# Attention masking moved from TensorE to GpSimd, and two query segments taken in one pass for half of the heads

## The chip, the cores and the metric

One Trainium2 chip, 8 cores, one program per core with no exchange between them. A core has TensorE (PE; its weight loads are listed as PEld), VectorE (DVE), ScalarE (ACT), GpSimd (POOL), SyncE (SP, which only starts transfers) and 16 DMA engines. Each engine runs its own list of instructions in order and waits on semaphores for the others. The metric is the device time of the slowest core, in microseconds.

## What is computed

A transformer layer on 2048 tokens of width 128: a layer norm, causal attention with 16 heads of width 8, a residual, a second layer norm, and a feed-forward part whose weights and inputs are rounded blockwise to FP4.

```python
q = x @ Wq.T; k, v = split(x @ Wkv.T, 2)        # 16 heads, dh = 8, N = 2048
sim = where(causal_mask, -max, (q * dh**-0.5) @ k.T)
e = exp(sim - max(sim)); out = (e @ v) / (sum(e) + eps); x = x + out @ Wo.T
h = silu(fp4(ln(x)) @ fp4(w_gate).T) * (fp4(ln(x)) @ fp4(w_up).T)
x = x + fp4(h) @ fp4(w_down).T
```

## The kernel before

Each core takes every eighth token as a query, 256 in all, in two **segments** s of 128 (segment 0 the early tokens, which see 8 key tiles of 128 keys; segment 1 the late ones, which see 16). Every core projects all keys and values itself. The 16 heads go in four **quads** g of 4 heads. A pair (s, g) is a **unit**; the list `UNITS` holds them, segment 0 first, and the 8 units are worked one after the other, overlapping.

A unit has these steps, each a tuple in the kernel's lists:

- `score`: queries on partitions, 512 keys on columns, in one bank of PSUM (5 banks for segment 0, 13 for segment 1, 72 in all). Four matmuls of 32 output rows fill a bank side by side (L1079), four more add a mask where the bank is on the diagonal (L1084). DVE reduces each bank to row maxima (L944, L946).
- `max`, `max_T`: DVE and then four small POOL instructions (L817 to L823) turn a unit's maxima into three bf16 parts; PE and ACT put them into the query operand, so that the next product gives score minus maximum.
- `prob`: for one key tile kt, the same scores transposed, keys on partitions (L1098): 8 matmuls for 4 heads. On the diagonal, key tile kt sees only the newest 128-16·kt' queries (kt' counts from the segment's first diagonal tile), and within them the 16 oldest columns per head are partly masked: 4 matmuls add `prob_mask` (L1103). ACT takes the exponential from PSUM into the fp32 ring `probs` of 12 slots (L854).
- `pv`: 4 heads' products of `V1` (8 columns and a column of ones) with those probabilities (L1121); each fp32 product is two matmul records, so 8 per key tile. They accumulate over key tiles in the bank `ACC_BANK`.
- `acc`, `out_T`: ACT copies the sum (L861), PE transposes it (L1154), DVE divides (L991 to L996) into `attn`.

After the four quads of a segment m come `attn_T`, `out_proj`, `f_stats`, `f_rstd` (POOL), `f_norm`, the FP4 rounding in 9 `quant` steps (steps 6 to 8 of the weights and of segment 0 on POOL, L714 to L718; the rest on DVE), `f_T`, `gate_up`, again `quant`, `h_T`, `down_0`, `down` and the store. `warm` steps are matmuls on the identity (L1048) that keep TensorE busy.

`make_orders()` decides the order on every engine ahead of time: it simulates the engines with fixed costs (`stages`), what each step needs (`needs`), a rank per kind of step (`rank`) and the banks (at most 2 hold scores, at most 5 hold probabilities). The program then issues that order unchanged. So a change of the costs or of the list of steps moves work on all engines.

Of the kernel before, what the change touches and what calls it, by code (L numbers as in the profile page):

```python
# [76 lines left out]
UNITS = [(s, g) for s in range(SEGS) for g in range(QUADS)]  # L77
# [41 lines left out]
def prob_subs(s, kt):  # L119

    return range(max(s * SUBS // SEGS, kt), (s + 1) * SUBS // SEGS)


def prob_width(s, kt):

    return SUB * len(prob_subs(s, kt))


def key_tiles(s):
    return (s + 1) * KEY_TILES // SEGS  # L130


def on_diagonal(s, kt):
    return kt >= s * KEY_TILES // SEGS
# [5 lines left out]
START = {"pe": 6.6, "act": 1.0, "vec": 4.3, "pool": 2.7, "sp": 0.7, "dma": 0.9}  # L140
LATENCY = 0.2
# [48 lines left out]
def stages(step):  # L190
# [6 lines left out]
    if kind in ("prob", "pv"):  # L197
        u, kt = a
        n = prob_width(UNITS[u][0], kt)
# [34 lines left out]
def needs(step, eng):  # L234
# [34 lines left out]
    if kind == "prob":  # L269
        u, kt = a  # L270
        if eng == "pe":
            return after("max_T", u)
        i = PROBS.index((u, kt))
        return after("pv", *PROBS[i - P_RING]) if i >= P_RING else []
    if kind == "pv":
        u, kt = a
        c = kt // TILES
        return (after("prob", u, kt) + after("proj_v", c) + after("counts", c) +
                (after("acc", u - 1) if kt == 0 and u > 0 else []))
    if kind == "acc":  # L280
# [34 lines left out]
PROBS = [(u, kt) for u, (s, _) in enumerate(UNITS) for kt in range(key_tiles(s))]  # L315


def all_steps():
# [7 lines left out]
    steps += [(kind, *p) for kind in ("prob", "pv") for p in PROBS]  # L326
    steps += [(kind, u) for kind in ("max", "max_T", "acc", "out_T") for u in range(len(UNITS))]
# [15 lines left out]

def rank(step):
# [30 lines left out]
def make_orders():  # L375
# [13 lines left out]
    fixed = [[("prob", *p) for p in PROBS], [("pv", *p) for p in PROBS]]  # L389
# [77 lines left out]
def bass_preln_attention_fp4_ffn(nc, x_keys, x_own, w_attn, w_gate_up, w_down, out):  # L467
# [21 lines left out]
    with ExitStack() as ctx:  # L489
# [22 lines left out]
        prob_mask = sb("prob_mask", [P, QUAD * SUB], BF16)  # L512
# [13 lines left out]
        units = len(UNITS)  # L526
# [50 lines left out]
        prob_filled, prob_done = sem("prob_filled"), sem("prob_done")  # L577
# [172 lines left out]
        def _(pool):  # L750
            chain = [0]

            def link(ins):
# [8 lines left out]
            c = link(nc.gpsimd.memset(prob_mask[:], 0.0))  # L762
# [480 lines left out]
```

## Time and profile before

| | |
|---|---|
| median of 3 runs | 124.48 us (122.47 to 124.92) |
| the profiled execution | 124.78 us |
| its span, first to last instruction, slowest core (core 3) | 122.9 us |
| spans of the 8 cores | 118.8 to 122.9 us |
| PE, PEld busy | 87%, 72% (2770 matmuls) |
| DVE, ACT, POOL busy | 74%, 56%, 35% |

The busy shares in 40 slices of 3.07 us of core 3, in tenths (9 is 90% or more), with the clock that TensorE was granted:

```profile
PE   3999999699999958888997998988797589999952
DVE  4789999389898967787998899779474036949600
ACT  4953584553386865555995886779689232120220
POOL 7568192775675200100020020022485805000440
PEclk9999999999999999999999999999999955899995
```

The first 8 slices are norms, projections and transfers, slices 9 to 32 attention, the rest the feed-forward part. A view of stretches gives, for each stretch, how long every engine was busy in it and how many instructions began. The chain of waits follows the end of the run back through what released what. "issue" there is time in which an engine waited for nothing that the profile records.

### The profile page before, as it was taken

To read this page: it belongs to the slowest core of one execution; us is meant where nothing else is said; L and a number is where in the kernel's file an instruction comes from. 1 tells how busy PE (TensorE), PEld (TensorE's weight loads), DVE (VectorE), ACT (ScalarE), POOL (GpSimd) and SP (SyncE) were. 2 spreads that over 40 slices of the span, in tenths; PEclk is the share of its full clock that TensorE was granted. 3 is DMA by queue.
4 is the path that set the end of the run, shared out by engine and by line. 5 is a ranking of instruction groups with operands and counts; after the bars stand their busy time and mean duration, and the time that the engine had idled before them with its cause. 6 is when DMAs were issued, how large, how long until landed. Compare 5 with 4: busy or idle time off the path is not lost.

```text
span 122.9 us, 6332 instructions; the slowest of 8 cores (118.8 to 122.9 us)
## 1 busy us (share of the span) xinstructions
PE 107.1 (87%) x2770; PEld 88.8 (72%) x2770; DVE 90.6 (74%) x287; ACT 69.1 (56%) x151; POOL 42.7 (35%) x104
## 2 busy tenths in 40 slices
PE   3999999699999958888997998988797589999952
PEld 3999698455798736745796786877577479999841
DVE  4789999389898967787998899779474036949600
ACT  4953584553386865555995886779689232120220
POOL 7568192775675200100020020022485805000440
PEclk9999999999999999999999999999999955899995
DMA  2993858767200000000000000000000000000000
GB/s 55 234 287 82 234 157 253 178 198 209 59 5 5 5 3 5 5 5 0 5 5 5 5 0 8 5 8 0 5 5 5 5 0 0 5 0 0 5 21 21
DMA packets 5166, 6.45 MB, mean 52 GB/s; under 512 B 635, under 2 KB 4219, under 8 KB 5139
## 3 DMA queue, kind: packets, MB, share of 16 engines
q1 hardware_dynamic: 4563, 4.74, 13.9%
q0 software_dynamic: 288, 0.79, 2.3%
q10 hardware_dynamic: 288, 0.52, 1.8%
q8 instruction: 22, 0.36, 1.2%
q14 instruction: 5, 0.04, 0.1%
HBM read 1.98 MB, written 0.13 MB: 17 GB/s over the span
## 4 chain that ended last, share of the span: by engine, by line
PE 73%; issue 8%; DVE 5%; DMA 3%; POOL 3%; ACT 2%; SPq 2%; POOLq 0%; ACTq 0%
PE ps L1121 14%; PE ps L1048 14%; PE ps L1079 13%; PE ps L1098 13%; DMA KP<-parts 3%; PE ps L1174 3%; PE ps L1141 3%; PE ps L1084 3%; SPq L742 2%; PE ps L1103 2%; PE ps L1154 2%; PE ps L1189 1%; ACT probs L854 1%; PE ps L1150 1%; PE ps L1135 1%
## 5 line engine op out<-in xcount | busy, mean ns | idle before, releaser
L854 ACT ACTIVATE probs<-ps 128x512 f32<-128x512 f32 (+3 forms) x96 | 40.7, 483 | 13.9 <-PE ps L1103 8.8
L944 DVE TENSOR_REDUCE part_max<-ps 128x1 f32<-128x512 f32 x64 | 40.7, 684 | 8.1 <-PE ps L1084 5.4
L1098 PE MATMUL ps<-QP,KP 128*32 128x256 bf16 (+7 forms) x768 | 33.5, 242 | 1.5 <-issue 0.9
L1079 PE MATMUL ps<-KP,QP 128*32 128x512 bf16 (+1 forms) x320 | 31.9, 360 | 2.8 <-issue 1.7
L1121 PE MATMUL ps<-probs,V 128*9 128x128 f32 (+7 forms) x768 | 32.2, 242 | 2.1 <-ACT probs L854 1.6
L1048 PE MATMUL ps<-ident_b 128*128 128x128 bf16 x370 | 27.0, 236 | 2.0 <-POOL ident_b L767 2.0
L1048 PEld LDWEIGHTS ps<-ident_b 128*128 128x128 bf16 x370 | 25.2, 108 | 3.9 <-POOL ident_b L767 2.0
L1098 PEld LDWEIGHTS ps<-QP,KP 128*32 128x32 bf16 x768 | 21.5, 96 | 4.9 <-ACT probs L854 1.9
L1121 PEld LDWEIGHTS ps<-probs,V 128*9 128x9 f32 x768 | 19.2, 90 | 5.7 <-ACT probs L854 1.8
L1103 PE MATMUL ps<-prob_mask,ident_b 128*32 128x64 bf16 x256 | 16.3, 192 | 1.3 <-issue 1.3
L817 POOL CAST neg_parts<-neg_max 128x4 bf16<-128x4 f32 x8 | 1.5, 187 | 42.2 <-DVE neg_max L952 42.2
L1079 PEld LDWEIGHTS ps<-KP,QP 128*32 128x32 bf16 x320 | 10.9, 96 | 4.6 <-issue 3.6
L714 POOL TENSOR_TENSOR q_a<-q_a,q_m 88x256 f32<-88x256 f32 (+2 forms) x10 | 5.7, 582 | 15.9 <-DVE q_m L712 15.9
L1103 PEld LDWEIGHTS ps<-prob_mask,ident_b 128*32 128x32 bf16 x256 | 9.8, 96 | 1.4 <-issue 1.4
L1084 PE MATMUL ps<-strip_mask,ident_b 128*32 128x256 bf16 x128 | 9.9, 273 | 0.8 <-issue 0.8
L904 ACT CAST QP<-ps 3x512 bf16<-3x512 f32 x8 | 4.6, 578 | 5.1 <-PE ps L1150 4.8
L946 DVE TENSOR_REDUCE part_max<-ps 128x2 f32<-128x512 f32 x8 | 5.5, 691 | 1.7 <-PE ps L1084 1.6
L917 ACT COPY hq_T<-ps 88x256 f32<-88x256 f32 x4 | 1.4, 368 | 8.0 <-PE ps L1181 7.9
L716 POOL TENSOR_TENSOR q_a<-q_a,q_m 88x256 f32<-88x256 f32 (+2 forms) x10 | 5.7, 578 | 0.2
L1084 PEld LDWEIGHTS ps<-strip_mask,ident_b 128*32 128x32 bf16 x128 | 4.4, 96 | 1.8 <-issue 1.8
L784 POOL TENSOR_TENSOR rstd<-var_eps,minus_half 128x4 f32<-128x4 f32 (+1 forms) x5 | 5.0, 1001 | 0.4
L991 DVE TENSOR_SCALAR den<-ps 128x4 f32<-128x4 f32 x8 | 1.2, 154 | 5.1 <-PE ps L1154 5.1
(109 smaller groups left out, 150.6 us busy)
## 6 DMA issues: line engine op xcount, KB each, us to landing
KP<-parts SPq DMA_DIRECT2D x19, 128.0 KB, 3.0
x_sb<-x_keys SPq DMA_DIRECT2D x3, 256.0 KB, 6.5
QP<-parts SPq DMA_DIRECT2D x5, 128.0 KB, 2.7
KP<-parts POOLq DMA_DIRECT2D x5, 128.0 KB, 2.8
wgu_in<-w_gate_up SPq DMA_DIRECT2D x1, 352.0 KB
wa<-w_attn ACTq DMA_DIRECT2D x1, 256.5 KB, 3.9
x_sb<-x_keys ACTq DMA_DIRECT2D x1, 256.0 KB, 6.0
wd_in<-w_down SPq DMA_DIRECT2D x1, 176.0 KB
```

Source lines behind the costliest of these rows:

```text
L714: ins = unit.tensor_tensor(a, a, m, ALU.add)
L716: ins = unit.tensor_tensor(a, a, m, ALU.subtract)
L784: nc.gpsimd.tensor_tensor(rstd[:, k, 0:t], var_eps[:, k, 0:t], minus_half[:, 0:t], ALU.pow).then_inc(rstd_done, 1)
L854: nc.scalar.activation(probs[:, i % P_RING, 0:n], ps[:, bank_of[step], 0:n], ACT.Exp).then_inc(prob_done, 1)
L944: ins = nc.vector.tensor_reduce(part_max[:, u, r, slot:slot + 1], filled_bank, AX_X, ALU.max)
L946: ins = nc.vector.tensor_reduce(part_max[:, u, 0:GROUPS:2, slot], filled_bank.rearrange("p (a w) -> p a w", w=w), AX_X, ALU.max)
L1048: pe.matmul(ps[:, ACC_BANK, P:2 * P], ident_b[:], ident_b[:], start=True, stop=True, skip_group_check=True)
L1079: mm = pe.matmul(ps[GROUP * h:GROUP * (h + 1), slot, col:col + w], QP[:, 2 * g + k, head, sub * SUB:(sub + 2) * SUB], KP[:, 2 * g + k, k0: ...
L1084: mm = pe.matmul(ps[GROUP * h:GROUP * (h + 1), slot, col - STRIP:col], ident_b[:, 0:GROUP], strip_mask[:], start=False, stop=True, skip_gr ...
L1098: mm = pe.matmul(tile[c:c + GROUP, k * w:(k + 1) * w], KP[:, 2 * g + k, kt * P + c:kt * P + c + GROUP], QP[:, 2 * g + k, :, subs.start * S ...
L1103: mm = pe.matmul(tile[c:c + GROUP].rearrange("p (h i) -> p h i", h=QUAD)[:, :, 0:SUB], ident_b[:, c:c + GROUP], prob_mask[:].rearrange("p ...
L1121: mm = pe.matmul(ps[GROUP * h:GROUP * h + DH + 1, ACC_BANK, P - n:P], V1[:, kt, g * QUAD + h, :], probs[:, i % P_RING, h * n:(h + 1) * n], ...
```

## The change

It does four things.

1. The mask matmuls (L1103, 4 on each of 64 diagonal steps) and `prob_mask` are gone. POOL zeroes the masked entries of `probs` after the exponential with an AFFINE_SELECT, and `pv` waits for that (`prob_masked`) on the diagonal.
2. The loop is no longer over 8 units but over 6 **runs**. In quads 1 and 2 a run takes both segments at once: 256-16·kt queries at key tile kt. Where four heads of it do not fit in a bank (kt 0 to 7) a `prob` step holds two heads, and the key tile has two such steps. Its `pv` is one step of 4 products of up to 256 columns. Since such a run is on the diagonal at all 16 key tiles, each of its 24 `prob` steps is masked. `acc`, `out_T` and the division take both segments together.
3. The runs are ordered so that segment 1 of quad 0 comes third; the last one is segment 1 of quad 3. `score` and `max` stay by unit, in the new order of units.
4. The planner's cost of `prob` and `pv` becomes the larger of streaming time and 16 ns per instruction; `prob` gets a POOL stage of 0.25 us.

```diff
-UNITS = [(s, g) for s in range(SEGS) for g in range(QUADS)]
+RUNS = [((0,), 0), ((0,), 3), ((1,), 0), ((0, 1), 1), ((0, 1), 2), ((1,), 3)]
+UNITS = [(s, g) for segs, g in RUNS for s in segs]
...
+def heads_at_once(run, kt):
+
+    return QUAD if QUAD * prob_width(run, kt) <= CHUNK else QUAD // 2
...
+ISSUE_EACH = 0.016
...
-        if kind == "pv":
-            return ("pe", 0.01 + n * 0.00167),
-        return ("pe", 0.01 + 4 * n / 2400 + 0.04 * on_diagonal(UNITS[u][0], kt)), ("act", 0.08 + 4 * n / 1200)
+    if kind == "pv":
+        return ("pe", max(QUAD * prob_width(*a) / 2400, 4 * QUAD * ISSUE_EACH)),
+    if kind == "prob":
+        run, kt, _ = a
+        heads, n = heads_at_once(run, kt), prob_width(run, kt)
+        on_pe = ("pe", max(heads * n / 2400, 4 * heads * ISSUE_EACH))
+        return (on_pe, ("act", 0.08 + heads * n / 1200)) + ((("pool", 0.25),) if on_diagonal(run, kt) else ())
...
+                if kind == "prob":
+
+                    run, kt, _ = a
+                    i, heads, n = prob_no[step], heads_at_once(run, kt), prob_width(run, kt)
+                    newest = probs[:, i % P_RING, 0:heads * n].rearrange("p (h i) -> p h i", h=heads)[:, :, 0:SUB]
+                    pool.wait_ge(prob_done, i + 1)
+                    nc.gpsimd.affine_select(out=newest, in_=newest, compare_op=ALU.is_ge, fill=0.0, base=CORES - 1,
+                                            pattern=[[0, heads], [CORES, SUB]],
+                                            channel_multiplier=-1).then_inc(prob_masked, 1)
...
-                    if on_diagonal(s, kt):
-                        for c in range(0, P, GROUP):
-                            mm = pe.matmul(tile[c:c + GROUP].rearrange("p (h i) -> p h i", h=QUAD)[:, :, 0:SUB],
-                                           ident_b[:, c:c + GROUP], prob_mask[:].rearrange("p (h i) -> p h i", h=QUAD),
-                                           start=False, stop=True, skip_group_check=True)
...
                     for h in range(QUAD):
-                        mm = pe.matmul(ps[GROUP * h:GROUP * h + DH + 1, ACC_BANK, P - n:P], V1[:, kt, g * QUAD + h, :],
-                                       probs[:, i % P_RING, h * n:(h + 1) * n], start=(kt == 0),
-                                       stop=(kt == key_tiles(s) - 1), skip_group_check=True)
+                        source = "prob", run, kt, h // heads * heads
+                        i, rows = prob_no[source], GROUP * h
+                        if h % heads == 0:
+                            if on_diagonal(run, kt):
+                                pe.wait_ge(prob_masked, mask_no[source] + 1)
+                            else:
+                                pe.wait_ge(prob_done, i + 1)
+                        mm = pe.matmul(ps[rows:rows + DH + 1, ACC_BANK, end - n:end], V1[:, kt, g * QUAD + h, :],
+                                       probs[:, i % P_RING, h % heads * n:(h % heads + 1) * n], start=(kt == 0),
+                                       stop=(kt == key_tiles(run) - 1), skip_group_check=True)
```

**The order on TensorE in the last part of attention.** Before, in the last unit, from its first diagonal key tile: L1098 is `prob`, L1103 the mask, L1121 `pv`.

```order
L1098 MATMUL ps<-QP,KP 32x256 x24
L1103 MATMUL ps<-prob_mask,ident_b 32x4x16 x4
L1154 MATMUL ps<-ident,acc_sb 128x128
L1121 MATMUL ps<-probs,V 9x128 x12
L1098 MATMUL ps<-QP,KP 32x224 x8
L1103 MATMUL ps<-prob_mask,ident_b 32x4x16 x4
L1121 MATMUL ps<-probs,V 9x128 x4
```

Now, at the same place (L1128 is `prob`, L1155 `pv`, L1192 `attn_T` and L1195 `out_proj` of segment 0):

```order
L1188 MATMUL ps<-ident,acc_sb 128x128 x2
L1155 MATMUL ps<-probs,V 9x128 x4
L1128 MATMUL ps<-QP,KP 32x256 x8
L1155 MATMUL ps<-probs,V 9x128 x4
L1128 MATMUL ps<-QP,KP 32x256 x8
L1192 MATMUL ps<-ident,attn 128x128
L1155 MATMUL ps<-probs,V 9x128 x4
L1128 MATMUL ps<-QP,KP 32x224 x8
L1195 MATMUL ps<-wa,attn_T 128x128
```

The mask rows are gone, and segment 0's attention output, complete only with the fifth run, is transposed and projected inside the last run.

**The order on GpSimd after the last maxima.** Before, behind the last `max` (L817 to L823) came the weights' rounding (L714 to L718) and the norm of segment 0 (L827, L829):

```order
L714 TENSOR_TENSOR q_a<-q_a,q_m 88x256
L716 TENSOR_TENSOR q_a<-q_a,q_m 88x256
L827 TENSOR_SCALAR f_var_eps<-f_mean_var 128x1
L829 TENSOR_TENSOR f_rstd<-f_var_eps,minus_half 128x1
L718 TENSOR_TENSOR wgu_in<-q_a,q_scale 88x256
```

Now (L800 is the masking, L735 to L739 the rounding, L852 and L854 the norm):

```order
L735 TENSOR_TENSOR q_a<-q_a,q_m 88x256
L800 AFFINE_SELECT probs<-probs 128x2x16 x13
L737 TENSOR_TENSOR q_a<-q_a,q_m 88x256
L800 AFFINE_SELECT probs<-probs 128x4x16 x7
L800 AFFINE_SELECT probs<-probs 128x64
...
L852 TENSOR_SCALAR f_var_eps<-f_mean_var 128x1
L854 TENSOR_TENSOR f_rstd<-f_var_eps,minus_half 128x1
L800 AFFINE_SELECT probs<-probs 128x4x16 x7
L800 AFFINE_SELECT probs<-probs 128x64
```

The masks share the queue with rounding steps that wait for DVE, and the last run's 8 masks stand behind the norm of segment 0.

**The order on DVE at the end.** Before, `gate_up` of segment 0 (L1024, L1027) stood behind segment 1's norm and rounding, and steps 3 to 5 of segment 0's second rounding came last, ahead of the two final additions (L1034):

```order
L716 TENSOR_TENSOR q_a<-q_a,q_m 128x176 x2
L718 TENSOR_TENSOR hg<-q_a,q_scale 128x176 x2
L707 SCALAR_TENSOR_TENSOR q_a<-hg,q_scale 128x176 x2
L710 TENSOR_SCALAR q_m<-q_a 128x176 x2
L712 TENSOR_SCALAR q_m<-q_m 128x176 x2
L1034 TENSOR_TENSOR y_sb<-ps,x 128x128 x2
```

Now `gate_up` of segment 0 (L1052, L1055) stands ahead of segment 1's norm (L1042):

```order
L1038 BN_AGGR f_mean_var<-f_stats 128x2
L1052 SCALAR_TENSOR_TENSOR th<-th,ps 128x176
L1055 SCALAR_TENSOR_TENSOR hg<-th,ps 128x176
L1052 SCALAR_TENSOR_TENSOR th<-th,ps 128x176
L1055 SCALAR_TENSOR_TENSOR hg<-th,ps 128x176
L1042 TENSOR_SCALAR fx<-x,f_mean_var,f_rstd 128x128
```

and the list ends with segment 1's rounding and the additions:

```order
L735 TENSOR_TENSOR q_a<-q_a,q_m 128x176 x2
L737 TENSOR_TENSOR q_a<-q_a,q_m 128x176 x2
L739 TENSOR_TENSOR hg<-q_a,q_scale 128x176 x2
L1062 TENSOR_TENSOR y_sb<-ps,x 128x128 x2
```

Steps 3 to 5 of segment 0's rounding, and so POOL's steps 6 to 8 of it, moved ahead of segment 1's `gate_up`.

## Rows read from the trace of the kernel before

**Rows 1.** Part 1 of the page: busy time, share, instructions of each engine.
```profile
PE 107.1 (87%) x2770; PEld 88.8 (72%) x2770; DVE 90.6 (74%) x287; ACT 69.1 (56%) x151; POOL 42.7 (35%) x104
```
**Rows 2.** Span and mean granted TensorE clock of two cores.
```profile
core 1: 118.8 us, clock 0.981
...
core 3: 122.9 us, clock 0.957
```
**Rows 3.** Stretches of core 3: length, PE, PEld, DVE, ACT, POOL busy (count), clock, DMA.
```profile
23.70:32.00 8.30, 8.30 (x129) 4.83 (x129) 6.90 (x13) 3.09 (x7) 5.52 (x10) 1.00 0.58 164
32.00:80.70 48.70, 43.65 (x1639) 34.75 (x1636) 41.49 (x80) 34.45 (x81) 7.92 (x29) 1.00 0.03 7
80.70:97.30 16.60, 13.59 (x567) 11.79 (x566) 9.91 (x51) 12.17 (x31) 8.95 (x21) 1.00 0.02 5
97.30:122.90 25.60, 21.11 (x214) 19.01 (x213) 12.93 (x65) 4.99 (x15) 5.43 (x12) 0.80 0.02 6
```
**Rows 4.** Chain of waits of core 3, end of attention: start, length, what.
```profile
91.89 0.56 issue
...
94.90 1.27 issue
...
96.38 0.92 PE ps L1121 x51
```
**Rows 5.** Stretches of core 3 between stops of PE, columns as in rows 3.
```profile
88.05:91.85 3.80, 3.27 (x127) 2.78 (x127) 3.05 (x16) 2.28 (x7) 2.99 (x5) 1.00 0.02 4
91.85:96.10 4.25, 2.49 (x130) 2.35 (x128) 1.74 (x14) 3.36 (x10) 2.69 (x9) 1.00 0.01 4
```
**Rows 6.** Part 3 of the page: a DMA queue, its packets, MB, share.
```profile
q8 instruction: 22, 0.36, 1.2%
```
**Rows 7.** Groups by shape, core 3: count, busy us, mean ns, idle before.
```profile
L854 ACT ACTIVATE probs<-ps 128x512 f32<-128x512 f32 x40 | 22.1, 603 | 5.2 <-PE ps L1098 3.8 <-PE ps L1103 0.8
...
L1103 PE MATMUL ps<-prob_mask,ident_b 128*32 128x64 bf16 x256 | 16.3, 192 | 1.3 <-issue 1.3
...
L854 ACT ACTIVATE probs<-ps 128x64 f32<-128x64 f32 x8 | 1.8, 223 | 3.5 <-PE ps L1103 3.5
```
**Rows 8.** Timeline of core 3: start, length of a series, engine, line, shape, count.
```profile
62.06 3.67 DVE L944 TENSOR_REDUCE part_max<-ps 128x1 f32<-128x512 f32 x6
...
78.51 2.13 ACT L854 ACTIVATE probs<-ps 128x512 f32<-128x512 f32 x4 [0.33 <-PE ps L1098]
```
**Rows 9.** Groups by shape on POOL, core 3, columns as in rows 7.
```profile
L714 POOL TENSOR_TENSOR q_a<-q_a,q_m 88x256 f32<-88x256 f32 x4 | 2.9, 729 | 2.4 <-DVE q_m L712 2.4
...
L800 POOL TENSOR_SCALAR V<-V,wa 128x16 f32<-128x16 f32 x1 | 0.4, 431 | 0.1
...
L773 POOL TENSOR_SCALAR_AFFINE_SELECT prob_mask<-prob_mask 128x64 bf16<-128x64 bf16 x1 | 0.3, 261 | 0.0
```
**Rows 10.** Chain of waits of core 1 from the last acc copy, columns as rows 4.
```profile
95.16 0.28 ACT acc_sb L861
...
98.55 0.19 DVE f_mean_var L1010
...
99.76 0.58 DVE fx L1014
...
102.71 0.26 DVE th L1024
...
103.95 0.49 DVE q_scale L700 x2
...
110.83 1.07 POOL q_a L714 x2
...
113.51 0.39 PE ps L1181 x2
...
114.41 2.05 PE ps L1189 x8
```
**Rows 11.** Timeline of core 1: the gate_up products, columns as rows 8.
```profile
98.11 1.43 PE L1174 MATMUL ps<-wgu_T,fxq_T 128*128 128x176 f32 x8 [0.25 <-ACT wgu_T L913]
```

More of the change, by code:

```diff
@@ L116, in bank_chunk, with prob_subs, prob_width, key_tiles @@
     return max((k0 + w - 1) // CHUNK for _, k0, w, _, _ in bank)
[L119 to L134, printed above, removed]
+def prob_subs(run, kt):
+    segs = RUNS[run][0]
+    return range(max(segs[0] * SUBS // SEGS, kt), (segs[-1] + 1) * SUBS // SEGS)
+def prob_width(run, kt):
+    return SUB * len(prob_subs(run, kt))
+def key_tiles(run):
+    return (RUNS[run][0][-1] + 1) * KEY_TILES // SEGS
+def on_diagonal(run, kt):
+    return kt >= RUNS[run][0][0] * KEY_TILES // SEGS
+def heads_at_once(run, kt):
+    return QUAD if QUAD * prob_width(run, kt) <= CHUNK else QUAD // 2
+def run_of(s, g):
+    return next(i for i, (segs, quad) in enumerate(RUNS) if quad == g and s in segs)
 ENGINES = ("pe", "act", "vec", "pool", "sp", "dma")
 START = {"pe": 6.6, "act": 1.0, "vec": 4.3, "pool": 2.7, "sp": 0.7, "dma": 0.9}
+ISSUE_EACH = 0.016
 LATENCY = 0.2
@@ L314 @@
 WARM_STEPS = [(where, i) for where, count in (("start", 64), ("x", 26), ("h", 26)) for i in range(count)]
-PROBS = [(u, kt) for u, (s, _) in enumerate(UNITS) for kt in range(key_tiles(s))]
+PROBS = [(run, kt, h) for run in range(len(RUNS)) for kt in range(key_tiles(run))
+         for h in range(0, QUAD, heads_at_once(run, kt))]
+PRODUCTS_OF = list(dict.fromkeys(p[:2] for p in PROBS))
 def all_steps():
@@ L325, in all_steps @@
     steps += [("score", u, j) for u, (s, _) in enumerate(UNITS) for j in range(len(score_banks(s)))]
-    steps += [(kind, *p) for kind in ("prob", "pv") for p in PROBS]
-    steps += [(kind, u) for kind in ("max", "max_T", "acc", "out_T") for u in range(len(UNITS))]
+    steps += [("prob", *p) for p in PROBS] + [("pv", *p) for p in PRODUCTS_OF]
+    steps += [(kind, u) for kind in ("max", "max_T") for u in range(len(UNITS))]
+    steps += [(kind, run) for kind in ("acc", "out_T") for run in range(len(RUNS))]
     steps += [("quant", job, i) for job in JOBS for i in range(Q_STEPS)]
@@ L341, with first_unit @@
         "pv_lag": -0.43}
+def first_unit(run):
+    segs, g = RUNS[run]
+    return UNITS.index((segs[0], g))
 def rank(step):
@@ L387, in make_orders @@
             before[step, eng] = need
-    fixed = [[("prob", *p) for p in PROBS], [("pv", *p) for p in PROBS]]
+    fixed = [[("prob", *p) for p in PROBS], [("pv", *p) for p in PRODUCTS_OF]]
     for kind in IN_ORDER:
@@ L475, in bass_preln_attention_fp4_ffn @@
     pv_no, shared_no = numbers("pe", "pv"), numbers("pe", *SHARED_USERS)
+    mask_no = numbers("pool", "prob")
     last_score = {s[1]: i + 1 for s, i in score_no.items()}
-    last_pv = {u: pv_no["pv", u, key_tiles(s) - 1] + 1 for u, (s, _) in enumerate(UNITS)}
+    last_pv = {run: pv_no["pv", run, key_tiles(run) - 1] + 1 for run in range(len(RUNS))}
     tanh_no, silu_no = numbers("act", "gate_up"), numbers("vec", "gate_up")
@@ L524, in bass_preln_attention_fp4_ffn @@
         parts = sb("parts", [P, blocks_n, 3, CHUNK], BF16)
-        units = len(UNITS)
+        units, runs = len(UNITS), len(RUNS)
         part_max = sb("part_max", [P, units, GROUPS, PARTS_MAX], F32)
@@ L1087, in _ @@
                 elif kind == "prob":
-                    u, kt = a
-                    s, g = UNITS[u]
-                    subs, w = prob_subs(s, kt), 2 * prob_width(s, kt)
-                    if kt == 0:
-                        wait_drained(pe, ("max_T", u))
-                    tile = ps[:, take(step), 0:2 * w]
-                    for k in range(2):
+                    run, kt, first = a
+                    segs, g = RUNS[run]
+                    subs, heads, w = prob_subs(run, kt), heads_at_once(run, kt), 2 * prob_width(run, kt)
@@ L1106, in _ @@
                     mm.then_inc(prob_filled, 1)
                 elif kind == "pv":
-                    u, kt = a
-                    s, g = UNITS[u]
-                    i, n = prob_no["prob", u, kt], prob_width(s, kt)
-                    pe.wait_ge(prob_done, i + 1)
-                    if g == 0 and kt % TILES == 0:
+                    run, kt = a
+                    segs, g = RUNS[run]
+                    heads, n = heads_at_once(run, kt), prob_width(run, kt)
+                    end = len(segs) * P
```

121 lines of the change are left out of this document (62 added, 59 removed).

## The prediction

> **What bounds the kernel now.** I read the page's busy shares, the cores' spans, the stretches by stage, the chain of waits, the groups by shape, and the order of instructions. TensorE is the busiest engine by far [rows 1]. The cores differ in two things: core 3 spends 25.6 us behind its last acc copy, core 1 only 118.8 - 95.2 = 23.6 us, and core 3's TensorE ran that stretch at a mean granted clock of 0.80 [rows 2, 3, 10]. Core 3 sets the time, so the sum is made on it, with core 1 for the tail at the higher clock.
>
> Attention has two stages. From 23.7 to 80.7 us scores are made; after the last one come only probabilities and value products. In the first stage DVE is busy 41.49 of 48.70 us from 32 us on, TensorE 43.65; in the second TensorE 13.59 of 16.60, ACT 12.17 [rows 3]. So TensorE holds the pace, with DVE close behind in one stage and ACT in the other.
>
> What costs TensorE its time is not columns alone. Adding up columns at 2.4 GHz (four matmuls of 32 output rows side by side) gives 45 us for the first stage's 57 and 11.5 for the second's 16.6. In the second TensorE starts 567 matmuls in 16.6 us, 29.3 ns each, wide or narrow. The chain shows it standing still in the middle of steps without any wait, for 0.56 and 1.27 us, and afterwards running 51 matmuls in 0.92 us [rows 4]. Between such stops lie 127 and 130 matmuls [rows 5], that is about 256 instructions with the weight loads, and the instruction queue moved 0.36 MB in 22 packets, 16 KB each [rows 6]: 5540 instructions of 64 bytes make 21.6 such packets. So I read the stops as waits for the next block of instructions, and a block of 128 matmuls lasts 3.5 to 4.3 us even where its columns need 2.3. Fewer instructions are then worth time, whatever their width.
>
> The Trainium skill's page "Runtime: NRT & Kernel Launch", section "Instruction fetch mechanics", says that instructions come in 16 KiB blocks of 256 and that crossing a boundary is mostly hidden. The block size agrees with this trace; the hiding does not, with 1.27 us at one boundary. If it were hidden everywhere, only columns would count, which is rival 3.
>
> **The change, part by part, on TensorE.** 256 mask matmuls go [rows 7], with them 256 x 64 columns / 4 / 2.4 GHz = 1.7 us of streaming. In the merged quads the 8 first key tiles of both segments share their instructions: 64 `prob` and 64 `pv` matmuls less per quad, 256 in all, columns unchanged. 512 of 2770 matmuls go, 4 blocks of 128. Counted in the order, up to the last score TensorE had 1782 matmuls in 57 us and has 1230 now, with 39.4 us of columns; behind it had 566 and has 593, with 14.8 us of columns. At 29.3 ns for each of the 512 the whole would be 15 us. I don't grant it, since the other engines are near.
>
> **First stage.** DVE now sets it. From 32 us to the last score it was busy 41.49 us [rows 3]. Back to back its reductions come every (3.67 - 0.69) / 5 = 0.60 us [rows 8], against the 0.636 us that they cover on average in a spaced series; with 62 of them there that takes 2 us off, and one output division less (0.5 us) with one more reduction inside (0.7): about 39.6 us at no idle time. It was at 41.49/48.70 = 85% while TensorE held it; I take 93% as a choice between that and 100%: 42.6 us, so the last reduction ends at 74.6, and the last score is issued 1.1 us before, at 73.5 (before: 80.7). Ends: 71 at 100%, 77.5 at 85%. Up to 32 us nothing changes, since transfers and projections set it.
>
> **Second stage.** It has more to do than before, because the merged runs come late. Behind the last score stand 42 exponentials with 15296 columns (before 26 with 9728). Back to back a 512-column one comes every (2.13 - 0.60) / 3 = 0.51 us [rows 8]; from 603 and 223 ns for 512 and 64 columns [rows 7] a column costs 0.85 ns, so 0.076 us is left for each instruction: 42 x 0.076 + 15296 x 0.00085 = 16.2 us. The same sum for before gives 10.2, and with its copies 11.6, against 12.17 busy [rows 3]. With `max_T` 0.6, two `acc` 0.5 and `attn_T` 0.3, ACT needs 17.6 us. TensorE needs 593 x 29.3 ns = 17.4 us, so they are level. I add 0.5 us of idle, and behind the last exponential mask, product and semaphores, 0.7 us.
>
> **GpSimd.** The masking instruction isn't in the trace on `probs`, but its pattern is, on the bf16 mask that the change drops: 128x64 took 261 ns. The other end is the strided fp32 TENSOR_SCALAR 128x16, 431 ns [rows 9]. I take 0.26, the same operation and pattern. 80 of them are 21 us on an engine that was busy 7.92 of 48.70 and 8.95 of 16.60 us. Up to the last score 46 masks (12 us) fit easily. Behind it stand 34 (8.9 us), one `max` (1.1), two weight roundings (2 x 2.1) and one of 1.6, and the norm of segment 0 (0.9): 16.7 of some 19 us, hidden but tight. Two waits stand in this queue. Step 6 of the weights waits for DVE some 4 us behind the last score, with the fifth run's masks behind it; ACT has a backlog of 9 exponentials meanwhile, which covers it, and without that cover it would cost 2 us. And the last 8 masks stand behind `f_rstd` of segment 0, which comes 4.6 us after that run's `acc` (95.16 to 99.76 in the same chain of segment 1 [rows 10]); 8 masks at 0.26 and a product make 7.0 us, against ACT's 6.1 to the same point: 0.9 us more. TensorE's last products are queued behind. Second stage: 17.6 + 0.5 + 0.7 + 0.9 = 19.7 us, and the last `acc` starts at 73.5 + 19.7 = 93.2 us (before 97.3).
>
> **The tail**, on core 1 [rows 10, 11]. (a) `out_proj` of segment 1 stands behind half of `gate_up` 0, 1.43 / 2 = +0.7 us. (b) `gate_up` 0 on DVE, 103.95 - 102.71 = 1.24 us, moves into the hole where DVE waited for `f_rstd`, 98.74 to 99.76: -1.24 + 0.2. (c) Steps 3 to 5 of segment 0 move ahead of segment 1, no change in the sum, but POOL's steps 6 to 8, 110.83 to 113.51, are no longer behind everything: -2.7. (d) A quarter of the 2.05 us of final products more stands before the last one: +0.5. Together -2.5: 23.1 us where core 3 had 25.6. The clock fell there at the lower level for 6.8 us on core 3; I expect the same, as TensorE waits at the same places.
>
> **Sum.** 93.2 + 23.1 = 116.3 us of span against 122.9, and 1.9 us lie around it (124.78 - 122.9), so 118.2; the profiled execution is 0.3 above the median 124.48. I forecast 118 us, 5% less. Its own range is 115 to 120.5.
>
> **Rivals.**
>
> 1. GpSimd becomes the bound. At 0.43 us a mask the second stage has 34 x 0.43 + 7.8 = 22.4 us on POOL: about 3 us more, 121 us. For it: fp32 in place with a stride, which the 261 ns row isn't. Against: 128x128 and 128x64 differ little on this engine. The Trainium skill's "GPSIMD Engine Reference", section "Specifications", says that POOL shares its SBUF ports with VectorE and contends when DVE reads two SBUF inputs; no run here shows it yet, and it would speak for this rival.
> 2. DVE stays at 85% in the first stage, because 2 score banks leave it waiting behind in-order TensorE: the stage ends where it did, and the longer second stage eats the tail's gain: 32 + 39.6 / 0.85 - 1.1 + 19.7 + 23.1 + 1.9 = 122 to 124.5 us, no change. For it: the 85% row. Against: the 85% were measured with TensorE busy 43.65 us of the 48.70, and its columns fall by 6 us there.
> 3. Block boundaries don't follow the count, only columns matter: -2.7 us of columns and -2.5 of tail, 119.5 us.
> 4. All 512 matmuls pay at 29.3 ns, as the other engines pack tighter than I think: 124.5 - 15 - 2.5 = 107 us. Against: ACT's 17.6 us in the second stage and DVE's 39.6 in the first are work, not waits.
> 5. Slower: the masks alone hold TensorE in the second stage. Place: `pv` on the diagonal, all of the merged runs. At 0.73 us a mask (the 88x256 row [rows 9]) POOL has 34 x 0.73 + 7.8 = 32.6 us there, 13 more than above: 131 us. It decides from 0.6 us a mask on. Against: the 261 ns.
>
> **Numbers.** Forecast 0.56; rival 1 0.13, rival 2 0.13, rival 3 0.08, rival 4 0.06, rival 5 0.04. Faster by over 2%, which is about what a measurement of this kernel can tell from no change, means below 122: the forecast, rivals 1, 3 and 4, 0.83. Same 0.13, slower 0.04. The range 114 to 122.5 takes in the forecast and rivals 1 and 3, and the near edge of rival 2.
>
> **What would show it.** In the changed kernel's profile: 2261 matmuls (3 `warm` ones more) and 18 instruction packets; last score near 73.5; DVE above 90% busy between 32 us and there; ACT near 90% behind it; the last `acc` near 93; masks near 0.26 us; DVE's last rounding followed at once by the final products, and a tail of 23. A mask above 0.4 us, a last score at 79 or later, or a long wait of `pv` for POOL would make the forecast wrong.

## The result and the profile after

The changed kernel takes 115.63 us, median of 4 runs (115.02 to 117.04), where the kernel before takes 124.16 in 4 runs beside it (122.47 to 124.92): ratio 0.937, 95% interval 0.923 to 0.951. Medians are over all runs, while ratios leave out the executions in which one die of 4 cores ran at a lower clock than the other, or that took over 1.5% more than the fastest of the same kernel. The profiled execution took 115.58 us, of which 113.8 are span. The forecast was 118.0 and the range 114 to 122.5.

Part 1 of its page, on its slowest core (core 1), then the instruction queue of part 3:

```profile
PE 101.6 (89%) x2261; PEld 81.3 (71%) x2261; DVE 88.9 (78%) x283; ACT 67.7 (59%) x149; POOL 60.2 (53%) x182
...
q8 instruction: 18, 0.29, 1.1%
```

Against [rows 1, 6] there are 509 matmuls and 4 blocks less. TensorE's busy time falls by 5.5 us, POOL's rises by 17.5. The 40 slices, each 2.85 us now:

```profile
PE   2979999979999977998989999589889869999983
...
DVE  4959999949989999999999999986003641998930
ACT  3972468537149636986488786789988832302220
POOL 7468368095748964004344353477897783207200
PEclk9999999999999999999999999999999995899999
```

DVE now reads 9 in every slice from 13 to 26, where it read 6 to 9, and hands over to ACT. The clock shows one short fall (slices 34 and 35) in place of a longer one and another at the end. Spans and granted clock of three cores:

```profile
core 1: 113.8 us, clock 0.985
...
core 3: 112.0 us, clock 1.000
...
core 5: 111.8 us, clock 1.000
```

Core 1 is the slowest; it is the only one whose clock fell to the lower level (1.2 GHz) early in the tail, at 94.0 us for 3.4 us. Stretches of core 1, columns as in [rows 3]:

```profile
32.00:70.80 38.80, 36.54 (x1103) 28.41 (x1106) 38.25 (x76) 27.50 (x63) 17.59 (x74) 1.00 0.03 7
70.80:91.80 21.00, 18.18 (x601) 13.41 (x591) 10.97 (x52) 17.64 (x48) 15.52 (x52) 1.00 0.02 5
91.80:113.80 22.00, 18.43 (x214) 16.95 (x214) 12.88 (x65) 5.06 (x15) 6.97 (x17) 0.92 0.03 7
```

and the last two of core 3:

```profile
70.50:91.50 21.00, 17.93 (x599) 13.55 (x591) 10.94 (x52) 17.61 (x48) 15.51 (x52) 1.00 0.02 5
91.50:112.00 20.50, 16.92 (x214) 15.53 (x213) 12.99 (x65) 5.07 (x15) 7.07 (x17) 1.00 0.03 8
```

In the first stage DVE is busy 38.25 of 38.80 us (98.6%; before 85%): it is the bound. In the second ACT is busy 17.64 of 21.00. The masks, in the groups by shape of core 1:

```profile
L800 POOL TENSOR_SCALAR_AFFINE_SELECT probs<-probs 128x64 f32<-128x64 f32 x48 | 11.3, 255 | 12.3 <-ACT probs L879 12.0
L800 POOL TENSOR_SCALAR_AFFINE_SELECT probs<-probs 128x32 f32<-128x32 f32 x32 | 7.3, 235 | 7.1 <-ACT probs L879 6.0
```

and what TensorE waits for, in the view of waits of core 1 (us in all, times, the longest):

```profile
PE ps L1183 <- POOL neg_parts L848: 3.1, 4, 1.2
...
PEld ps L1155 <- POOL probs L800: 1.8, 7, 0.4
...
PE ps L1155 <- POOL probs L800: 0.6, 2, 0.3
```

POOL waits for exponentials, hardly ever the other way. TensorE's longest waits are now those of `max_T` (L1183) for a unit's maxima.

### The profile page after: what moved, and what is told of

Read it like the earlier page. It is cut to its first block, busy times and chain, and to the rows that moved or that the text cites. A ratio compares the mean times of both kernels' runs of the same rounds, so it can differ in the third digit from the quotient of the medians.

```text
span 113.8 us, 5376 instructions; the slowest of 8 cores (111.8 to 113.8 us)
## 1 busy us (share of the span) xinstructions
PE 101.6 (89%) x2261; PEld 81.3 (71%) x2261; DVE 88.9 (78%) x283; ACT 67.7 (59%) x149; POOL 60.2 (53%) x182
## 4 chain that ended last, share of the span: by engine, by line
DVE 44%; PE 34%; issue 5%; POOL 5%; ACT 4%; DMA 3%; SPq 3%; ACTq 0%; POOLq 0%
DVE part_max L971 29%; PE ps L1076 11%; PE ps L1107 3%; DMA KP<-parts 3%; DVE part_max L973 3%; PE ps L1208 3%; PE ps L1174 3%; PE ps L1155 3%; SPq L763 3%; PE ps L1128 2%; DVE KP L957 2%; ACT probs L879 2%; PE ps L1168 1%; PE ps L1223 1%; POOL q_a L737 1%
## 5 line engine op out<-in xcount | busy, mean ns | idle before, releaser
L879 ACT ACTIVATE probs<-ps 128x512 f32<-128x512 f32 (+9 forms) x96 | 39.6, 507 | 9.2 <-PE ps L1128 8.1
L1155 PE MATMUL ps<-probs,V 128*9 128x128 f32 (+15 forms) x640 | 31.3, 257 | 0.6 <-POOL probs L800 0.6
L1128 PE MATMUL ps<-QP,KP 128*32 128x256 bf16 (+15 forms) x640 | 31.3, 257 | 0.0
L800 POOL TENSOR_SCALAR_AFFINE_SELECT probs<-probs 128x64 f32<-128x64 f32 (+1 forms) x80 | 18.5, 247 | 19.3 <-ACT probs L879 18.0
L1076 PEld LDWEIGHTS ps<-ident_b 128*128 128x128 bf16 x373 | 23.3, 102 | 3.9 <-POOL ident_b L787 2.0
L1128 PEld LDWEIGHTS ps<-QP,KP 128*32 128x32 bf16 x640 | 19.0, 96 | 3.3 <-DVE attn L1024 0.2
L1155 PEld LDWEIGHTS ps<-probs,V 128*9 128x9 f32 x640 | 17.4, 90 | 5.2 <-POOL probs L800 1.8
L735 POOL TENSOR_TENSOR q_a<-q_a,q_m 88x256 f32<-88x256 f32 (+2 forms) x10 | 5.7, 576 | 5.8 <-DVE q_m L733 5.8
L1183 PE MATMUL ps<-ident_b,neg_parts 128*3 128x128 bf16 x32 | 3.1, 218 | 3.5 <-POOL neg_parts L848 3.1
L737 POOL TENSOR_TENSOR q_a<-q_a,q_m 88x256 f32<-88x256 f32 (+2 forms) x10 | 5.7, 576 | 0.3
L1183 PEld LDWEIGHTS ps<-ident_b,neg_parts 128*3 128x3 bf16 x32 | 1.8, 84 | 5.1 <-ACT probs L879 4.7
L895 ACT CAST parts<-qk_rest 128x512 bf16<-128x512 f32 x5 | 3.1, 618 | 3.1 <-POOL qk_rest L673 1.8
L1174 PE MATMUL ps<-xn_T,wa 128*128 128x512 f32 (+1 forms) x10 | 4.8, 582 | 0.0
```

The source lines that it names most:

```text
L735: ins = unit.tensor_tensor(a, a, m, ALU.add)
L737: ins = unit.tensor_tensor(a, a, m, ALU.subtract)
L800: nc.gpsimd.affine_select(out=newest, in_=newest, compare_op=ALU.is_ge, fill=0.0, base=CORES - 1, pattern=[[0, heads], [CORES, SUB]], chan ...
L879: nc.scalar.activation(probs[:, i % P_RING, 0:n], ps[:, bank_of[step], 0:n], ACT.Exp).then_inc(prob_done, 1)
L1076: pe.matmul(ps[:, ACC_BANK, OWN:OWN + P], ident_b[:], ident_b[:], start=True, stop=True, skip_group_check=True)
L1128: mm = pe.matmul(tile[c:c + GROUP, k * w:(k + 1) * w], KP[:, pair, kt * P + c:kt * P + c + GROUP], QP[:, pair, :, subs.start * SUB:subs.st ...
```

## The experiments

Each row below is one profiled execution, read core by core: when the last `score` starts, when the last `acc` copy starts, and what is left from there to the end (the tail), as medians over the 8 cores. The times are medians of 4 or 5 runs; those of the kernel before beside them were 123.84 (e1 to e4), 123.37 (e5, e7, e9, e10) and 123.82 (e6, e8, v1, v2), 7 runs each.

| kernel | matmuls | time, us | last score | last acc | tail |
|---|---|---|---|---|---|
| before | 2770 | 124.16 | 80.0 | 95.6 | 24.9 |
| after | 2261 | 115.63 | 71.0 | 91.9 | 20.4 |
| e1 mask matmuls 1 column wide | 2770 | 122.77 | 79.8 | 95.6 | 25.2 |
| e2 no mask matmuls | 2514 | 117.26 | 73.8 | 87.9 | 24.2 |
| e3 masks to GpSimd alone | 2520 | 120.50 | 75.6 | 91.2 | 24.2 |
| e4 merge alone | 2581 | 120.35 | 71.1 | 95.4 | 21.0 |
| e5 every mask twice | 2261 | 126.88 | 73.2 | 100.1 | 22.2 |
| e6 quad 0, segment 1, fifth | 2258 | 116.98 | 71.1 | 91.7 | 20.5 |
| e7 384 one-column matmuls more | 2645 | 119.54 | 71.7 | 93.7 | 20.3 |
| e8 planner without 16 ns | 2270 | 118.61 | 74.9 | 89.6 | 24.7 |
| e9 after, without masks | 2261 | 115.91 | 70.7 | 90.7 | 22.3 |
| e10 old place of the rounding | 2261 | 118.90 | 70.7 | 91.9 | 24.5 |

**Columns or instructions (e1, e2).** Both start from the kernel before.

```diff
 # e1
-                            mm = pe.matmul(tile[c:c + GROUP].rearrange("p (h i) -> p h i", h=QUAD)[:, :, 0:SUB],
-                                           ident_b[:, c:c + GROUP], prob_mask[:].rearrange("p (h i) -> p h i", h=QUAD),
+                            mm = pe.matmul(tile[c:c + GROUP, 0:1], ident_b[:, c:c + GROUP], prob_mask[:, 0:1],
 # e2
-                    if on_diagonal(s, kt):
-                        for c in range(0, P, GROUP):
...
```

> The kernel before, with each mask matmul cut from 64 columns to 1, so 256 instructions stay and 1.6 us of columns go (the mask is then not applied, so the output is not the reference's). Theory: TensorE pays for the number of instructions, in blocks of 128 matmuls. Then nothing moves: last acc copy near 96 us (median of the cores), time within 1 us of the kernel before. Rival: it pays for columns. Then the last acc copy comes 1.6 us earlier.

> The kernel before without the 256 mask matmuls and nothing in their place (probabilities are not masked, so the output is not the reference's); the order is the same. Theory (number of instructions): two blocks of 128 matmuls fewer; at 29.3 ns each 7.5 us, of which DVE in the first stage and ACT in the second leave about 6: last acc copy near 90 us, time near 118 us. Rival (columns alone): 1.7 us less, 122.5 us. The stops of TensorE stay 128 matmuls apart in either case.

With 1 column in place of 64 the last `acc` starts where it did, 95.6 us. With the instructions gone it starts at 87.9, 7.7 us earlier; 256 x 29.3 ns is 7.5. The stretches of core 0, e1:

```profile
79.90:95.50 15.60, 13.53 (x567) 11.76 (x566) 10.42 (x51) 12.19 (x32) 8.02 (x19) 1.00 0.03 6
```

and e2:

```profile
32.00:74.00 42.00, 41.12 (x1434) 31.94 (x1434) 39.97 (x79) 33.08 (x80) 7.91 (x29) 1.00 0.03 8
74.00:88.20 14.20, 13.05 (x513) 11.20 (x502) 10.60 (x52) 12.48 (x34) 6.91 (x18) 1.00 0.02 5
```

e1's second stage is that of before: ACT works 12.19 us in it (before 12.17), and a matmul comes every 27.5 ns. In e2 it is 27.7 ns for fewer, so the stretch shrinks with the count, and DVE rises to 39.97/42.00 = 95% in the first. The columns of the mask were worth nothing, their instructions 7.7 us.

The pauses follow the count too: the last two of e1 in attention stand behind matmuls 2370 and 2498 (0.57 and 1.20 us from start to start), where core 3 of the kernel before has them (0.82 and 1.45). But the pauses are the smaller part. In e1's stretch above TensorE idles 2.07 us of 15.60, and while it runs its 567 matmuls still take 23.9 ns each. So a cost per instruction is shown; how much of it is the supply of blocks, and how much a floor of each matmul, no run separates.

**Instructions put back (e7).** Into the changed kernel, ahead of each `prob`'s products:

```diff
+                    for c in range(0, P, GROUP):
+                        pe.matmul(tile[c:c + GROUP, 0:1], ident_b[:, c:c + GROUP], ident_b[:, 0:1],
+                                  start=True, stop=True, skip_group_check=True)
```

> The changed kernel with 4 matmuls of one column added to each of the 96 steps that make probabilities: 384 instructions pairs more and 0.04 us of columns. Theory (number of instructions): 761 matmuls behind the last score at 29.3 ns make 22.3 us where it takes 20.9 now, and TensorE stops again at every 128 matmuls; the last acc copy comes 1.5 to 4 us later. Rival (columns): nothing moves, last acc copy at 92.

The last `acc` moves from 91.9 to 93.7. The time, 119.54, has a wide spread (117.05 to 122.97; the profiled run is the 117.05), so the trace is the better witness. In the changed kernel none of TensorE's long pauses in attention stand a block apart: they stand before `max_T`, before `acc`'s transposes and before products that wait for masks. In e7 pauses of 0.50, 0.46, 1.37 and 0.90 us come back behind matmuls 1865, 1993, 2120 and 2374, that is 128, 127 and 2 x 127 apart. The chain of waits of core 0 has the middle two as:

```profile
80.82 0.30 issue
...
83.36 1.21 issue
```

This is the block pattern of [rows 4, 5] again. But 384 matmuls cost 1.8 us here, 4.7 ns each, not 29: DVE and ACT had taken the pace over, and only what goes beyond their time shows.

**Each half alone (e3, e4).** e3 is the kernel before, unit by unit in its old order, with its masks moved to GpSimd and the mask's POOL stage in the planner. e4 is the changed kernel with the mask matmuls put back and `prob_masked` gone:

```diff
+                    if on_diagonal(run, kt):
+                        for c in range(0, P, GROUP):
+                            mm = pe.matmul(tile[c:c + GROUP].rearrange("p (h i) -> p h i", h=heads)[:, :, 0:SUB],
...
-                            if on_diagonal(run, kt):
-                                pe.wait_ge(prob_masked, mask_no[source] + 1)
```

> The kernel before with part 1 of the change alone: 64 masks on GpSimd in place of 256 matmuls, units as before, planned anew. If the masks on GpSimd are hidden, it equals the kernel without mask matmuls within 1 us, near 118 us. If the wait for GpSimd costs, it is 2 us or more above it. If merging the segments gives little, it is near the changed kernel's 115.6 us.

> The changed kernel with the masks as matmuls again: runs, their order and the merged segments stay, 320 mask matmuls (4 on each of 80 diagonal steps) come back, GpSimd masks nothing. 192 matmuls in all fewer than before. Theory (number of instructions): last acc copy near 96 us as TensorE holds the pace again in both stages, and the new order of the tail gives 2.5 us: 120 to 121 us. Rival (columns alone): the second stage is set by ACT and the first by DVE as in the changed kernel, 117 us.

On time alone they are worth nearly the same, 3.3 and 3.5 us, and their sum is less than the 8.5 us (124.16 - 115.63) of both together. But they earn it in different places. e3 brings the end of attention forward by 4.4 us (95.6 to 91.2) and leaves the tail nearly as it was. e4 leaves the end of attention where it was (95.4) and shortens the tail by 3.9. e4's stretches, core 2:

```profile
32.00:71.20 39.20, 34.88 (x1125) 26.07 (x1128) 38.78 (x77) 24.50 (x54) 7.95 (x29) 1.00 0.03 8
71.20:95.80 24.60, 22.19 (x901) 17.74 (x890) 11.41 (x48) 21.13 (x57) 9.02 (x18) 1.00 0.02 5
```

The scores end almost 9 us earlier than before, and 901 matmuls are left, 27.3 ns each: the merge moved work from the first stage to the second. Together with the masks' removal it ends attention at 91.9, no earlier than e3. So the masks' move gives attention's gain. The tail's gain comes with e4 but is not the merge's as such: e4 also has the planner's 16 ns per instruction, and e8 below, with the merge and without the 16 ns, has a tail of 24.7 us.

e3 is no free removal of the matmuls. It was to be within 1 us of e2 if its masks were hidden; it is 3.2 us slower, and its attention ends 3.3 us later (91.2 against 87.9). On all 8 cores TensorE stands 1.7 or 1.8 us before it transposes the rounded input of segment 0, which GpSimd finishes late (in e2 at most 0.4 us). Core 0 of e3, view of waits:

```profile
PE ps L1173 <- POOL fx L720: 1.7, 1, 1.7
```

GpSimd's queue holds the masks besides that rounding. That they delay it is argued from the order, not shown by a run.

**The masks' price (e5, e9).** In the changed kernel each mask is done twice (e5), or left out (e9):

```diff
 # e5
+                    n = link(nc.gpsimd.affine_select(out=newest, in_=newest, compare_op=ALU.is_ge, fill=0.0, base=CORES - 1,
+                                                     pattern=[[0, heads], [CORES, SUB]], channel_multiplier=-1))
+                    pool.wait_ge(pool_chain, n)
 # e9
-                    pool.wait_ge(prob_done, i + 1)
-                    nc.gpsimd.affine_select(out=newest, in_=newest, compare_op=ALU.is_ge, fill=0.0, base=CORES - 1,
...
```

> The changed kernel with every GpSimd mask executed twice (the second changes nothing), order unchanged. Theory: the masks are hidden in the first stage and GpSimd is nearly full in the second (15.5 us busy of 20.7). Then the last score stays at 71, and 34 more masks of 0.25 us behind it make GpSimd the bound: last acc copy 3 to 5 us later, near 96. Rival (masks hidden with room): the last acc copy moves by less than 1 us.

> The changed kernel without the GpSimd masks and with the value products waiting for ACT alone (probabilities are not masked, so the output is not the reference's); order unchanged. It tells what masking on GpSimd still costs. By the prediction's sum 0.9 us for the last run's masks behind the norm and 0.3 in the last chain: last acc copy near 90.7. Rival (GpSimd delays products all along the second stage): near 88.5.

Without masks attention ends at 90.7: they cost 1.2 us in it. Twice as many cost 8.2 us more (100.1), which is 4.5 us later than before the change. The runs, 124.36 to 127.43 us, are no faster than those of the kernel before beside them (122.41 to 125.07). The last `acc` was expected near 96 and the last score at 71; the score came at 73.2, so doubled masks cost 2.2 us in the first stage too, and no run shows why. Second stage of core 0, in the changed kernel:

```profile
71.80:92.80 21.00, 17.93 (x600) 13.55 (x591) 10.96 (x52) 17.60 (x48) 15.59 (x52) 1.00 0.01 4
```

in e9:

```profile
70.70:90.60 19.90, 17.55 (x598) 13.25 (x587) 11.44 (x48) 17.57 (x47) 7.66 (x15) 1.00 0.02 5
```

in e5:

```profile
72.80:99.70 26.90, 21.66 (x598) 12.53 (x587) 10.81 (x52) 18.11 (x48) 23.33 (x89) 1.00 0.01 4
```

ACT's work stays at about 18 us while POOL's goes 7.66, 15.59, 23.33. The stretch is 2.3 us longer than ACT's work without masks, 3.4 with them, and 3.6 longer than POOL's work with two. GpSimd is no bound at 0.25 us a mask and is the bound at twice that. In e5 the weight load of `pv` waits for it, in the view of waits of core 0:

```profile
PEld ps L1158 <- POOL probs L803: 11.5, 28, 1.2
```

e9's time is no better than the changed kernel's although attention ends earlier: its tail is 22.3 us. The clock fell for 3.4 us at about 94 us on 5 of 8 cores (on 1 in the changed kernel), and these have 22.2 to 22.9; the other three have 20.7 to 21.0, against 20.1 to 20.5 in the changed kernel. What is worth 1.2 us in one stage was lost in the next, mostly to the clock.

**The order of the rounding in the tail (e10).** Steps 3 onward of segment 0's second rounding wait in the plan for segment 1's, as they stood before the change:

```diff
         if i > 0:
-            return after("quant", job, i - 1, extra=SAME_ENGINE)
+            return after("quant", job, i - 1, extra=SAME_ENGINE) + (
+                after("quant", ("h", 1, 1), Q_STEPS - 1) if job[:2] == ("h", 0) and i == 3 else [])
```

> The changed kernel with steps 3 to 8 of segment 0's second rounding planned behind segment 1's, as before the change. Attention unchanged, last acc copy at 92. Theory (the tail is shorter since GpSimd's three steps no longer stand behind everything): the stretch behind the last acc copy is 2.5 to 3 us longer, 23 us. Rival (it is shorter because TensorE's clock does not fall there): it stays near 20.5.

Attention is untouched (91.9), the tail 4.1 us longer (24.5), where 2.5 to 3 were expected. The time is 118.90 us, ratio to before 0.955 (0.944 to 0.965). Chain of waits of core 0 at the end, e10, where L1216 is `h_T` and L1224 `down`:

```profile
108.21 1.06 POOL q_a L736 x2
109.28 1.03 POOL q_a L738 x2
110.30 0.45 POOL hg L740
110.76 0.14 issue
110.89 0.39 PE ps L1216 x2
...
111.92 1.92 PE ps L1224 x8
```

and of the changed kernel's core 3, from its last rounding steps on DVE:

```profile
106.15 0.51 DVE q_a L737 x2
106.65 0.26 DVE hg L739
106.92 0.14 issue
107.05 0.65 PE ps L1215 x4
107.70 1.43 PE ps L1223 x12
```

2.54 us of POOL are back on the path, as in [rows 10], and 8 final products take 1.92 us where 12 take 1.43, because they run at the lower clock. It fell on every core of e10 at 110 to 113 us, and before at 114 to 119. In the changed kernel it fell at the end on three cores only, at 113.6 to 114.5, and these were done by then.

**The planner's 16 ns (e8) and the order of the runs (e6).**

```diff
 # e8
-ISSUE_EACH = 0.016
+ISSUE_EACH = 0.0
 # e6
-RUNS = [((0,), 0), ((0,), 3), ((1,), 0), ((0, 1), 1), ((0, 1), 2), ((1,), 3)]
+RUNS = [((0,), 0), ((0,), 3), ((0, 1), 1), ((0, 1), 2), ((1,), 0), ((1,), 3)]
```

> The changed kernel with the planner's cost per instruction set to 0, so it plans with columns alone, as before the change. Only the order moves. If the order matters little where DVE (first stage) and ACT (second) are the bounds: within 1 us of the changed kernel. If the 16 ns per instruction are what packs TensorE's work well: 2 us or more slower.

> The changed kernel with the runs in the order of before: the merged quads 1 and 2 third and fourth, then segment 1 of quads 0 and 3. The masks behind the last score fall from 34 to 16 or so, and segment 0 is complete one run earlier, but the exponentials behind the last score hardly change in number. Theory (second stage set by ACT and TensorE together, GpSimd hidden but for 1.2 us): the last acc copy moves by less than 1.5 us either way. Rival (placing segment 1 of quad 0 third is what makes the merge pay): the last acc copy comes 2 us or more later.

e6 gives the same attention and tail within 0.2 us; its time, 116.98 (114.41 to 117.19), overlaps that of the changed kernel. Its profiled time, 117.19, is set by core 5 alone (115.4 us of span, the others at most 112.5), whose clock fell at 26.3 us, ahead of the runs that e6 reorders. The third place of that run is worth nothing measurable. e8 is slower than the changed kernel (ratio to before 0.969, 0.957 to 0.980), but not in attention. Core 0:

```profile
32.00:74.70 42.70, 41.34 (x1220) 27.84 (x1221) 40.22 (x81) 31.09 (x75) 20.26 (x84) 1.00 0.03 7
74.70:89.50 14.80, 13.74 (x489) 10.66 (x477) 9.74 (x47) 13.13 (x36) 10.94 (x36) 1.00 0.02 5
```

With cheaper steps in the plan more of them are laid into the first stage, TensorE is busy 97% of it beside DVE's 94%, and attention ends 2.3 us earlier (89.6). The tail is 4.3 us longer: segment 0's last rounding is behind everything on POOL again (`105.73 1.07`, `106.81 1.03`, `107.83 0.45` for L735, L737, L739 in its chain), and 7 of 8 cores lose clock at 90 to 95 us.

**A version that waits less for the maxima (v1, v2).** Since `max_T` showed TensorE's longest waits, the plan was told that POOL's part of `max` takes longer (v1), and `acc` on ACT too (v2):

```diff
-    "max": (("vec", 0.1), ("pool", 0.9)), "max_T": (("pe", 0.25), ("act", 0.55)),
+    "max": (("vec", 0.1), ("pool", 1.6)), "max_T": (("pe", 0.25), ("act", 0.55)),
 # v2 only
-    "acc": (("act", 0.2),), "out_T": (("pe", 0.11), ("vec", 0.5)), "attn_T": (("pe", 0.11), ("act", 0.2)),
+    "acc": (("act", 0.6),), "out_T": (("pe", 0.11), ("vec", 0.5)), "attn_T": (("pe", 0.11), ("act", 0.2)),
```

> The changed kernel with the planner's GpSimd cost of a unit's maxima raised from 0.9 to 1.6 us. TensorE now waits 0.6 to 1.4 us at each of five transposes of the maxima. If these waits are what is left to gain: the one behind the last score shrinks from 1.4 us and the last acc copy comes 1 us earlier. If DVE and ACT cover them: nothing.

> As the version with dearer maxima, and the acc copy planned at 0.6 us in place of 0.2 (it takes 0.39 us for two segments, and TensorE waited 0.7 and 0.8 us for it twice). If these waits count: 0.5 to 1.5 us faster than the changed kernel, near 114.5 us. If ACT covers them: the same.

v1: 115.79 us (115.01 to 116.03), last `acc` 92.3, tail 20.2. v2: 116.91 (116.23 to 118.88), 92.2 and 21.0. Neither is better than the changed kernel. In v1 the waits themselves did go, on every core; core 1 has for L1183

```profile
PE ps L1183 <- POOL neg_parts L848: 0.3, 1, 0.3
```

where the changed kernel has 3.1 us in 4 waits. Attention ends no earlier for it, so these waits did not hold the pace. The attention of e8 with the tail of the changed kernel would give 89.6 + 20.4 = 110.0 us of span on the median core against 112.5, if the two go together. It was not tried.

## Why the prediction was right or wrong

**TensorE pays per instruction: right, and shown.** e1 and e2 separate it from columns, and e7 brings the block pattern back. Rival 3 is out. So is rival 4: the 29.3 ns hold only while TensorE has the pace, and e7's 4.7 ns are what a matmul is worth once DVE and ACT have it. 2261 matmuls and 18 packets came as counted. The Trainium skill's "Runtime: NRT & Kernel Launch", section "Instruction fetch mechanics", has the crossing of a block mostly hidden; e7's 1.37 us at one crossing disagrees. The changed kernel, where TensorE no longer holds the pace, comes near it: its attention has at most one pause of TensorE over 0.15 us on any core that no wait explains, and that one lasts 0.26 us. Rival 3's own price is off as well: 2.7 us of columns do not follow from the figures given, which make 1.7 for the masks and 56.5 - 54.2 = 2.3 for both stages.

**First stage: right mechanism, DVE's share mis-sized.** The step put 93% between 85 and 100 as a choice; it is 98.6%. The same sum with 100% gives 32 + 39.6 - 1.1 = 70.5, and the last score starts at 70.8, not 73.5: -2.7 us. The 85% of [rows 3] was no property of the reductions and their two banks. Their share went to 95% in e2 already, when only matmuls had been taken from TensorE. That also settles rival 2.

**Second stage: ACT's work right, its idle time too small.** 17.6 us were summed and 17.64 measured, but the stretch is 21.0, not 19.7: +1.3. ACT idles 3.4 us where 2.1 were given (0.5, 0.7 and 0.9). The step gave nothing for waiting on the unit's maxima behind the last score: ACT waits 0.84 us for `max_T` at 74.4, while TensorE stands still for 1.44 us. ACT's row and the last copy's, timeline of core 1:

```profile
74.39 0.58 ACT L931 CAST QP<-ps 3x512 bf16<-3x512 f32 x1 [0.84 <-PE ps L1183]
...
91.76 0.27 ACT L887 COPY acc_sb<-ps 128x128 f32<-128x128 f32 x1 [1.18 <-PE ps L1155]
```

The end wait of 1.18 us was forecast as 0.7 + 0.9 = 1.6. e9 takes the masks out and gains 1.2 us in all. ACT's other waits are two for `prob` products (0.35 and 0.44) and one for `attn_T` (0.44). The wait for the maxima is a place where ACT idled, not a shown cause of the 1.3 us: v1 removed most of it and gained nothing. What else keeps the stage longer than ACT's work stays open.

**The masks: right at 0.26 (255 and 235 ns on average), and rival 1 is out.** But the averages hide a few dear masks. All 80 of core 1 (ns: shortest, median, longest), then two masks of the same shape, and the DVE instruction beside the first of them (us: start, length):

```profile
L800 POOL TENSOR_SCALAR_AFFINE_SELECT probs<-probs x80: 210/252/389, 34.2 to 91.2; 128x64 f32<-128x64 f32 x48, 128x32 f32<-128x32 f32 x32
...
L800 POOL TENSOR_SCALAR_AFFINE_SELECT probs<-probs x1: 387/387/387, 77.2 to 77.2; 128x32 f32<-128x32 f32 x1
...
L800 POOL TENSOR_SCALAR_AFFINE_SELECT probs<-probs x1: 213/213/213, 79.4 to 79.4; 128x32 f32<-128x32 f32 x1
...
77.16 0.34 DVE L728 SCALAR_TENSOR_TENSOR q_a<-wd_in,q_scale 128x176 f32<-128x176 f32 x1
```

Three masks of core 1 took 379 to 389 ns, each beside such a rounding instruction of the weights, which reads two tensors from SBUF. Beside DVE's reductions from PSUM the same shape took 213, as it did beside no DVE instruction at all. That agrees with the Trainium skill's "GPSIMD Engine Reference", section "Specifications", by which VectorE and GpSimd share their SBUF interfaces and contend when a DVE instruction has two SBUF inputs. Not every such pair shows it: beside the shorter rounding of `fx` masks of 128x64 kept 248 to 254 ns. The effect is rare here, as 36.9 of DVE's 38.25 us in the first stage are reductions from PSUM. Rival 5's point of decision, 0.6 us a mask, was set high: with twice 0.25 (e5) attention already ends 4.5 us later than before.

**The tail: order right, clock wrong.** On core 3 of the changed kernel f_norm comes 5.6 us behind the last `acc` (97.08 - 91.5), against 4.6 in [rows 10]: +1.0, where (a) and the 0.2 of (b) said +0.9. From there to the end it is 14.9 us against 19.0: -4.1, where (b), (c) and (d) said -3.4. The difference lies in the final products of (d) and in their clock: 12 of them take 1.43 us at the higher clock, where 8 took 2.05 at the lower one in [rows 10], so -0.6 us in place of +0.5. e10 gives (c), with the clock that goes with it, as 4.1 us. The failed step is "I expect the same" for the clock. It stays up through the tail on 7 of 8 cores, whose tail is 20.1 to 20.5 us, and falls for 3.4 us on core 1, with 22.0. That fall costs 1.5 us and makes core 1 the slowest. That it fell on 5 cores of e9, with the same order and only the masks gone, shows how little decides it. Why it stays up in the changed kernel is open.

**The sum.** 116.3 - 2.7 + 1.3 - 1.1 = 113.8 us of span. The errors partly cancel: the forecast is 2.4 us above the median and inside its range. What it did not see is the split. It had 4.1 us of gain in attention and 2.5 in the tail; the medians over cores are 3.7 and 4.5. More than half of the gain lies in a stage that the change does not name, through the planner's order: e10 gives back 4.1 of the tail's 4.5 us by one constraint, and e8 4.3 by the planner's cost. That the total came out close is in part luck.

## What to carry to other kernels

Where matmuls are many and narrow, count them as well as their columns: here 256 one-column matmuls cost what 256 wide ones did. When the engine that holds the pace is relieved, look at the next one's back-to-back rate, not at the share it had while it waited: DVE reached 98.6%. It is a bound and not always met: ACT came to 84% in the second stage. And where a planner sets the order, look at stages that the change does not touch: the same cost constant gave 4.3 us in the tail and took 2.3 in attention. Test, too, whether a wait that looks long holds the pace: 2.8 us of waits for maxima went in v1, and the time stayed.

## What the runs showed of the hardware beyond that

- An AFFINE_SELECT in place on fp32 took 255 ns for 128x64, no more than the 261 on bf16 of [rows 9], and 213 for 128x32 undisturbed, 16% less for half the width. Beside DVE's rounding of the weights, with two inputs in SBUF, three of the latter took 379 to 389 ns on core 1.
- Pauses of TensorE stood behind the same matmuls, 2370 and 2498, whether the mask matmuls had 64 columns or 1.
- A change of 1.2 us in the end of attention (e9) was followed by a clock fall on 5 cores in place of 1, and 1.9 us more of tail.
